# Whole transfers for the Toeplitz tile and the x tiles, and both context products ahead of the first convolution

### Which function is being tuned?

```python
def _L0_cond_ref(x, c, weight, c_weight, bias):
    out = lax.conv_general_dilated(x, weight, window_strides=(1,), padding=[(4, 4)],
                                   dimension_numbers=('NCH', 'OIH', 'NCH'), feature_group_count=4)
    ctx = jnp.einsum('nd,od->no', c, c_weight)
    return out + ctx[:, :, None] + bias[None, :, None]
...
x = x + _L0_ffn_ref(_L0_cond_ref(x, cond_128, ...), ...)   # logits, top 2, x @ W_base.T + lora_out
x = x + _L1_ffn_ref(_L1_cond_ref(x, cond_128, ...), ...)   # MLP, mixed kernels, gate, x @ W_base.T + moe
```

### What does the change do?

`toep` comes as one transfer of 512 KB (128 rows of 4 KB in place of twice 128 rows of 2 KB), and each `xc` tile as one of 516 KB in place of two of 258 KB. `cond` is issued behind the whole first x tile. The waits follow: both band halves wait for the one transfer, both x halves of a tile too, and the loads of tiles 2 and 3 wait for all readers of the buffer. The second context product stands ahead of the first convolution. The arithmetic and the bytes are the same.

```diff
--- before.py
+++ after.py
@@ -153,9 +153,9 @@
         gat = [ctx.enter_context(nc.psum_tensor(f"gat{i}", [P, HALF], F32)) for i in range(2)]
 
 
-        s_xc = [[sem(f"s_xc_{t}_{e}") for e in range(2)] for t in range(TILES)]
+        s_xc = [sem(f"s_xc{t}") for t in range(TILES)]
         s_x = [sem(f"s_xin{t}") for t in range(TILES)]
-        s_toep = [sem(f"s_toep{b}") for b in range(2)]
+        s_toep = sem("s_toep")
         s_cond = sem("s_cond")
         s_mlp = sem("s_mlp")
         s_kern = sem("s_kern")
@@ -244,13 +244,12 @@
 
         @block.sync
         def _(sp):
-            def load_conv(t, e):
+            def load_conv(t):
                 if t >= 2:
-                    sp.wait_ge(s_xh, 2 * (t - 2) + e + 1)
-                    sp.wait_ge(*low_there(t - 2, e))
-                g0 = e * GROUPS
-                sp.dma_start(xc[:, t % 2, g0:g0 + GROUPS, :], x_conv[t, :, g0:g0 + GROUPS, :])\
-                    .then_inc(s_xc[t][e], 16)
+                    sp.wait_ge(s_xh, 2 * (t - 2) + 2)
+                    for e in range(2):
+                        sp.wait_ge(*low_there(t - 2, e))
+                sp.dma_start(xc[:, t % 2, :, :], x_conv[t, :, :, :]).then_inc(s_xc[t], 16)
 
             def load_piece(p):
                 if p >= STAGES:
@@ -261,25 +260,21 @@
             def load_x(t):
                 sp.dma_start(res[:, t, :], x[t * P:(t + 1) * P, :]).then_inc(s_x[t], 16)
 
-            def load_band(b):
-
-                sp.dma_start(toep[:, PH * b:PH * (b + 1), :], bass.AP(conv_w.tensor, conv_w.offset + PH * b * CH, [
-                    [conv_w.shape[1] * CH, CG], [CH, PH], [1, PH * CH]])).then_inc(s_toep[b], 16)
-
-            load_band(0)
-            load_band(1)
-            load_conv(1, 0)
-            load_conv(1, 1)
+            def load_band():
+
+                sp.dma_start(toep[:, :, :], bass.AP(conv_w.tensor, conv_w.offset, [
+                    [conv_w.shape[1] * CH, CG], [CH, PH], [1, 2 * PH * CH]])).then_inc(s_toep, 16)
+
+            load_band()
+            load_conv(1)
             for p in range(LAYER_PIECES):
                 load_piece(p)
-            load_conv(2, 0)
-            load_conv(2, 1)
+            load_conv(2)
             load_x(0)
             for p in range(LAYER_PIECES, LAYER_PIECES + 3):
                 load_piece(p)
             load_x(1)
-            load_conv(3, 0)
-            load_conv(3, 1)
+            load_conv(3)
             for p in range(LAYER_PIECES + 3, LAYER_PIECES + 5):
                 load_piece(p)
             sp.dma_start(kern_t[:, :, :], kern).then_inc(s_kern, 16)
@@ -354,17 +349,12 @@
 
         @block.scalar
         def _(act):
-            def load_conv(t, e):
-                g0 = e * GROUPS
-                act.dma_start(xc[:, t % 2, g0:g0 + GROUPS, :], x_conv[t, :, g0:g0 + GROUPS, :])\
-                    .then_inc(s_xc[t][e], 16)
-
             def split_high(p):
                 act.wait_ge(s_piece[p], 16)
                 nc.scalar.activation(pieces[p][1], staged(p), ACT.Copy, scale=S_W).then_inc(s_split_h, 1)
 
             def split_x(t, e):
-                act.wait_ge(s_xc[t][e], 16)
+                act.wait_ge(s_xc[t], 16)
                 if t >= 2:
                     act.wait_ge(s_fill, 2 * (t - 2) + 2)
                 g0 = e * GROUPS
@@ -436,13 +426,12 @@
                         .then_inc(s_aggh, 1)
 
             def band_high(b):
-                act.wait_ge(s_toep[b], 16)
+                act.wait_ge(s_toep, 16)
                 nc.scalar.activation(band[:, 0, PH * b:PH * (b + 1), :], toep[:, PH * b:PH * (b + 1), :], ACT.Copy,
                                      scale=S_CONV).then_inc(s_band_h, 1)
 
-            load_conv(0, 0)
+            act.dma_start(xc[:, 0, :, :], x_conv[0, :, :, :]).then_inc(s_xc[0], 16)
             act.dma_start(cond[:, :], cond_t).then_inc(s_cond, 16)
-            load_conv(0, 1)
             band_high(0)
             split_x(0, 0)
             band_high(1)
@@ -933,8 +922,8 @@
 
             warm_up(13)
             context(0)
+            context(1)
             conv(0)
-            context(1)
             conv(1)
 
             for n, k, i in ((0, 0, 0), (0, 0, 2), (0, 0, 1), (0, 1, 0), (0, 1, 2), (0, 1, 1), (0, 2, 0), (0, 2, 2)):
```

### What does the profiler show before the change?

One profiled execution on the slowest core, in us unless ns is written; L12 is line 12 of the kernel. 1 busy time (PEld: TensorE's weight loads), 2 busy tenths in 40 slices (PEclk: granted clock), 3 DMA queues, 4 the chain that ended last, 5 costly groups with the idle time before them and its releaser, 6 DMA issues.

```text
span 140.9 us, 2478 instructions; the slowest of 8 cores (136.6 to 140.9 us)
## 1 busy us (share of the span) xinstructions
PE 133.7 (95%) x988; PEld 79.5 (56%) x988; DVE 88.1 (62%) x179; ACT 49.7 (35%) x83; POOL 19.6 (14%) x33
## 2 busy tenths in 40 slices
PE   6917999999999999999999999999999999999993
PEld 2417985555657463754646455646464646464562
DVE  0405499967788798995798679674852453335021
ACT  3305479877323814430390860401230012101000
POOL 0003588900002002020200120200020000000000
PEclk9985699999999999999999999999999999999999
DMA  4899978999999999808570247362116120003022
GB/s 122 192 271 322 325 271 214 265 302 295 282 364 309 309 296 309 187 2 151 165 133 5 55 94 152 29 121 98 55 19 130 51 105 0 0 4 145 0 79 74
DMA packets 7499, 22.21 MB, mean 158 GB/s; under 512 B 928, under 2 KB 1312, under 8 KB 7488
## 3 DMA queue, kind: packets, MB, share of 16 engines
q1 hardware_dynamic: 5760, 17.12, 37.7%
q0 software_dynamic: 1296, 4.33, 16.5%
q10 hardware_dynamic: 432, 0.60, 2.0%
HBM read 19.96 MB, written 2.10 MB: 157 GB/s over the span
## 4 chain that ended last, share of the span: by engine, by line
PE 90%; DMA 7%; SPq 0%; ACT 0%; DVE 0%; issue 0%
PE acc L803 59%; PE mix L859 9%; PE gat L797 8%; PE acc L827 7%; DMA toep<-conv_w_dram 7%; PE mix L876 4%; PE mix L921 1%; PE acc L887 1%; PE gat L837 1%; SPq L266 0%; ACT band L440 0%; PE gat L912 0%; DVE res L636 0%; PE mix L905 0%; PE gat L914 0%
## 5 line engine op out<-in xcount | busy, mean ns | idle before, releaser
L803 PE MATMUL acc<-w,ah 128*128 128x512 f16 (+2 forms) x272 | 68.2, 367 | 0.0
L803 PE MATMUL acc<-w,al 128*128 128x512 f16 (+2 forms) x136 | 40.1, 366 | 0.0
L803 PEld LDWEIGHTS acc<-w,ah 128*128 128x128 f16 x272 | 24.5, 98 | 22.4 <-issue 0.8
L503 DVE SCALAR_TENSOR_TENSOR w<-stage,w 128x1160 f16<-128x1160 f32 (+1 forms) x16 | 21.5, 1367 | 1.3 <-ACT w L364 1.3
L379 ACT ACTIVATE ah<-act 128x512 f16<-128x512 f32 x16 | 9.6, 630 | 32.2 <-DVE act L536 20.0
L803 PEld LDWEIGHTS acc<-w,al 128*128 128x128 f16 x136 | 12.7, 98 | 12.7
L364 ACT ACTIVATE w<-stage 128x1160 f16<-128x1160 f32 (+1 forms) x16 | 17.9, 1159 | 0.0
L859 PE MATMUL mix<-band,xp 128*128 128x128 f16 x192 | 13.8, 241 | 3.7 <-ACT band L440 3.7
L797 PE MATMUL gat<-w,ah 128*128 128x136 f16 (+1 forms) x128 | 16.2, 223 | 0.0
L859 PEld LDWEIGHTS mix<-band,xp 128*128 128x128 f16 x192 | 13.2, 111 | 4.4 <-ACT band L440 3.9
L797 PEld LDWEIGHTS gat<-w,ah 128*128 128x128 f16 x128 | 10.9, 98 | 4.8
(11 more groups left out here) (103 smaller groups left out, 132.9 us busy)
## 6 DMA issues: line engine op xcount, KB each, us to landing
stage<-w_l_dram SPq DMA_DIRECT2D x8, 580.5 KB, 10.2
stage<-w_l_dram SPq DMA_DIRECT2D x8, 580.0 KB, 11.8
res<-b_l_dram POOLq DMA_DIRECT2D x8, 512.0 KB, 6.0
res<-x_dram SPq DMA_DIRECT2D x4, 512.0 KB, 13.7
out_dram<-res SPq DMA_DIRECT2D x7, 256.0 KB, 2.5
xc<-x_conv_dram SPq DMA_DIRECT2D x6, 258.0 KB, 9.8
stage<-lora_b_dram SPq DMA_DIRECT2D x2, 512.0 KB, 5.3
xc<-x_conv_dram ACTq DMA_DIRECT2D x2, 258.0 KB, 6.3
```

Source lines behind the costliest of these rows:

```text
L503: return nc.vector.scalar_tensor_tensor(out=dst, in0=full, scalar=scale, in1=high, op0=ALU.mult, op1=ALU.subtract).then_inc(done, 1)
L803: nc.tensor.matmul(sums(n, c0, c1), operand(n, a, k), w[:, k, b, c0:c1], start=(k == 0 and i == 0), stop=False)
```

### How long did it take before?

| | |
|---|---|
| Time of the measured runs | 143.0 us (142.53 to 143.12) |
| Span of the profiled execution, slowest core | 140.9 us (core 4) |
| Spans of cores 0 to 7 | 138.6, 140.8, 138.6, 140.4, 140.9, 140.0, 140.8, 136.6 us |
| Mean granted clock of cores 0 to 7 | 0.988, 0.976, 0.988, 0.976, 0.976, 0.988, 0.976, 1.000 |
| Busy on core 4: PE, DVE, ACT, POOL | 133.7, 88.1, 49.7, 19.6 us |
| Chain that ended last, by engine | PE 90%, DMA 7%, all of that `toep` |
| `toep` halves, issue to landing | 4.2 and 9.3 us |
| DMA moved | 22.21 MB, mean 158 GB/s |

### What was predicted before the run?

It took TensorE to bound the kernel, 95% of the span its own work, so only the first 20 us could change. Sum: -1.2 + 1.2 - 1.2 - 0.5 = -1.7 us, giving 141.3 us, from 138.8 to 143.6.

### Faster or slower?

Run time went up by 1.6%.

The kernel got slower: 145.24 us (144.94 to 145.31, 4 runs) against 143.06 us (142.53 to 143.29, 4 runs), a ratio of 1.0164 with a 95% interval of 1.0136 to 1.0192. 141.3 us had been predicted. In some executions the cores of one die run slower than the others; all ratios here compare undisturbed executions alone, with a 95% interval, and need not be the exact quotient of two medians.

The account below looks back on a forecast made before the run.

Parts of the forecast that it names:

- The step that failed: TensorE's start: 1.24 us of context work moves from behind the first convolution into idle time, booked as 1.2 us gained.
- conversions in one row: Before the first convolution: two pairs of conversions now follow the Toeplitz tile's landing, 1.2 us lost.
- an earlier tile: Start-up transfers: the whole Toeplitz tile lands 1 to 1.5 us earlier on the slow cores, booked as 1.2 us gained.
- the clock: TensorE after the start-up stall: a few tenths of clock given back, booked as 0.5 us gained.
- the strongest way to the slower side: Start-up: tile no earlier or later, context operands late, stall grows at low clock: 144.2 us; slower by over 0.5%: 0.18.
- a shorter lull in the transfers: DMA at 4 to 6 us, 158 GB/s against 329 later: fewer transfers, issued about 0.6 us earlier, shrink the lull.

### Why was the prediction wrong?

It forecast 141.3 us, 1.7 us faster, and the kernel became 2.2 us slower (143.06 to 145.24), outside the range of 138.8 to 143.6.

**The main cause is the place of the context operands in ScalarE's queue.** In the kernel before, their 68 KB are issued behind 258 KB of the first x tile and used at 5.13 us (mean of 8 cores); in the changed kernel they follow all 516 KB and are used at 9.31 us. Two instructions wait for them with all that stands behind them in their engine's list: the first context product on TensorE, and on VectorE the scaling of a part of them, ahead of the low half of the Toeplitz band. With the kernel before changed in this one respect, operands behind both x halves, the time rose from 142.15 to 144.81 us, a ratio of 1.017, against 1.018 for the whole change beside it. With the changed kernel's operands put ahead of the x tile, everything else kept, the ratio to the kernel before was 0.994. And between two kernels with both products ahead of the convolution and no transfer merged, moving only this issue cost 3.8 us (145.66 to 149.46 us).

**The step that failed** is the one that moved 1.24 us of context work into TensorE's idle time and booked it as a gain. The sum (1.2 us gained by that move, 1.2 lost by conversions in one row, 1.2 gained by an earlier tile, 0.5 by the clock) has no term for the operands themselves. The idle time existed, but they had moved as well: on all 8 cores they were used only 0.2 to 1.3 us after ScalarE could start on the whole Toeplitz tile. On the slowest core both products ran from 10.85 to 14.52 us, ahead of the convolution, at the granted clock of 0.50, so they cost 3.67 us, not the 1.24 us moved. With early operands the same 16 matmuls took 1.90 us in time that was idle. Even then the move alone was worth less than 1.2 us: the kernel before with only the order changed was at 0.997 (0.993 to 1.001). The prediction did name the late operands, as the strongest way to the slower side and at 144.2 us, but only together with a later or unchanged Toeplitz tile; it needed no such thing, as the tile came 1.0 us earlier in the mean, and its price was 1.0 us short.

**The landing of the Toeplitz tile was forecast rightly in size.** It was to come 1 to 1.5 us earlier on the slow cores. ScalarE's first use of the complete tile moved from 9.85 to 8.85 us in the mean of 8 cores, and on the five slow ones from 10.56 to 9.03, by 0.5 to 2.6 us each. The reason given, a shorter lull in the transfers, is borne out in part: in 4 to 6 us the engines moved 188 GB/s in place of 161 (means of 8 cores). That gain could not reach the end, as TensorE was then held by the context products.

**The clock was not given back.** A few tenths of a microsecond had been booked for it. The mean granted clock rose on no core and fell on four; the core that had been fastest, at 1.00 from 10 to 14 us before, was at 0.71 and 0.50 there.

**Conversions in one row** were priced at 1.2 us. Where nothing else held TensorE, with merged transfers and the operands issued first, the convolution began 1.21 to 1.83 us after ScalarE could start on the whole tile (1.45 in the mean), against 0.69 us before, so this step came to 0.5 to 1.1 us, 0.8 in the mean, part of it a wait for the x tile. Merging shows no cost on balance: that kernel was at 0.994 (0.990 to 0.998), and one without merging in the same order at 0.997 (0.993 to 1.001). These two also differ in where the operands are issued, so what merging is worth by itself was not isolated.

**The end was read from the wrong engine.** The prediction followed TensorE alone. TensorE's start of the main products did not shift by the loss: on core 4 they began at 19.91 us before and at 19.67 after, and in the mean of 8 cores 0.9 us later, while the spans grew by 1.9 us. But VectorE's first low part of a weight piece moved from 18.79 to 19.90 us, and TensorE waited for it afterwards (0.97 us idle in 17 to 30 us, 0 before). On all eight cores, before and after, the span ends 121.9 to 122.2 us behind that VectorE instruction. On core 1 its delay of 2.67 us is made up of a convolution that starts 3.11 us later, less 1.09 us regained up to VectorE's second addition of its results (3.82 us behind that start in place of 4.91), and 0.65 us more from there on, as VectorE's pair of subtractions takes 2.23 us in place of 1.47 beside a subtraction of GpSimd.

One page of the Trainium skill bears on this. "DMA: Bandwidth & Descriptors", section "Queues, rings and completion order", says that each DMA engine takes the descriptors of one issuing engine's row in ring order, and that a completion increment lands only after every earlier write of that DMA engine, across its queues. By that rule a small transfer can be counted complete no earlier than the writes ahead of it on its DMA engines, those of the other queue too. The trace agrees: the operands are used 4.2 us later than before, and not with the x tile ahead of them in their queue, which landed at 6.7 us on core 1, but at 10.83 us, beside the Toeplitz tile of the other queue (10.00). Whether the bytes ahead in the queue or the writes of the other queue held them is not shown. The same page's section "Rules for kernel authors" advises to coalesce many small transfers into a large one, and names 64 KB as the size under which one pays mostly overhead. The halves merged here had 256 KB, above that; the tile came 1.0 us earlier in the mean, and behind the wait for the operands no time was won by it.

**What stays open** is how much of the cost the order of the products carries when the operands are late. With merged transfers and the old order the ratio was 1.006 on one chip; with nothing merged and the old order 1.017 on another, equal to the whole change. The two kernels were not run on the same chip, and the intervals (up to 1.010, from 1.012) do not meet. That the late operands alone cost as much as the whole change may be two further effects that cancel. With late operands and merged transfers, both products first made VectorE's first low part of a weight piece 0.8 to 1.1 us later (18.39 to 19.50 and 19.21 us). Merging gave about as much back: with late operands and both products first, the ratio was 1.022 with nothing merged and 1.016 and 1.018 with the merged transfers. These readings are from single profiled executions or across chips, and no run separates the two. That early operands remove the whole cost doesn't depend on it.

### What carries over to other kernels?

When transfers are merged, list what each queue issues behind them: a small operand that an early instruction of an engine waits for belongs ahead of the large tile. Here it was used at 2.9 us when issued first, at 5.1 us behind a half tile and at 9.3 us behind the whole one. Work moved into idle time is a gain only if its operands land before the idle time ends; if not, it stands ahead of the critical work, and at the clock granted then (0.50 here, 3.67 us in place of 1.90). And before pricing a start-up, find the instruction whose distance to the end is the same on all cores; here it was on VectorE, with 122 us in all sixteen readings, although TensorE is busy 94 to 95% of the span.

### What did the runs show of the hardware?

- A float32 context matmul (128x64) took 125 ns at full granted clock (8 in 1.00 us) and 229 ns at 0.50 (16 in 3.67 us).
- 68 KB behind 516 KB in the same queue landed 4 us after them (10.8 against 6.7 us on core 1), near the transfer of the other queue; issued first, they were used at 2.9 us in the mean.
- On core 4, two VectorE subtractions (128x512, float32 inputs) took 1.47 us with no GpSimd subtraction beside them and 2.22 us beside one (128x516), which itself went from 1.13 to 1.59 us. The Trainium skill's "SBUF — State Buffer", section "SBUF: two separate sides", says that VectorE instructions with two SBUF inputs and GpSimd instructions that read SBUF hold one port pair by an exclusive lock. The trace agrees in that both engines lose when they meet. On cores 1, 3, 4 and 6 the pair took 1.47 to 1.48 us before and 2.22 to 2.23 after. On core 4 GpSimd starts 1.96 us behind VectorE's first addition of the convolution's results in both kernels, while VectorE's pair starts 3.10 us behind it before and 1.88 us after.
- Chips differ: the kernel before took 143.06, 146.29 and 142.15 us on three occasions, the second and third on different chips. In the kernel with only the order changed, on the chip of the 146.29 us, core 1 was granted less in the main work too (0.89 and 0.86, in the column behind the five engines):

```profile
20.00:30.00 10.00, 9.67 (x54) 4.81 (x55) 10.00 (x11) 7.04 (x8) 7.18 (x15) 0.89 0.86 230
30.00:40.00 10.00, 10.00 (x65) 5.51 (x64) 4.62 (x13) 6.09 (x9) 0.00 (x0) 0.86 0.97 298
```
